# Attention fronts by blocks, key spreading between maxima, and experts on gate-scaled tokens with gates spread by DMA

**Trace summary.** One profiled execution on the slowest core, in us unless ns is written; L12 is line 12 of the kernel. 1 busy time (PEld: TensorE's weight loads), 2 busy tenths in 40 slices (PEclk: granted clock), 3 DMA queues, 4 the chain that ended last, 5 costly groups with the idle time before them and its releaser, 6 DMA issues. The chain is left out here.

```text
span 1859.0 us, 25976 instructions
## 1 busy us (share of the span) xinstructions
PE 1690.6 (91%) x10028; PEld 806.8 (43%) x10028; DVE 1301.7 (70%) x1856; ACT 1173.7 (63%) x2406; POOL 176.6 (10%) x165
## 2 busy tenths in 40 slices
PE   6699999999999999757899999999885898799998
PEld 4233333333333333245444444455553565345443
DVE  4988888888888887048888677575464466355654
ACT  5078888888888888733477777777545554333432
POOL 1000000000000000110000010111344000100100
PEclk9599999999999999878799999999988799799999
DMA  2000000000000000010000000000000001000000
GB/s 95 0 1 1 1 1 1 1 1 1 1 1 1 1 1 1 1 46 0 1 1 1 1 1 1 1 2 1 1 1 1 12 1 63 27 1 6 6 1 12
DMA packets 4811, 13.87 MB, mean 7 GB/s; under 512 B 360, under 2 KB 2416, under 8 KB 4336
## 3 DMA queue, kind: packets, MB, share of 16 engines
q1 hardware_dynamic: 4688, 12.21, 2.0%
HBM read 11.16 MB, written 1.05 MB: 7 GB/s over the span
## 5 line engine op out<-in xcount | busy, mean ns | idle before, releaser
L636 DVE TENSOR_REDUCE a_part_max<-a_ps 128x2 f32<-128x1024 f32 x512 | 602.1, 1221 | 83.7 <-PE a_ps L495 82.9
L621 ACT ACTIVATE a_probs<-a_ps 128x512 f32<-128x512 f32 x1024 | 532.8, 614 | 127.9 <-PE a_ps L553 125.5
L636 DVE TENSOR_REDUCE f_part_max<-f_ps 128x2 f32<-128x1024 f32 (+3 forms) x320 | 327.4, 1061 | 121.7 <-PE f_ps L495 65.4
L553 PE MATMUL a_ps<-a_q_shift,a_KA 64*128 64x512 f32 x1024 | 365.8, 446 | 3.6 <-POOL a_q_shift L476 2.4
L621 ACT ACTIVATE f_probs<-f_ps 128x512 f32<-128x512 f32 (+3 forms) x640 | 300.3, 538 | 99.0 <-PE f_ps L553 47.9
L495 PE MATMUL a_ps<-a_KA,a_q_open 64*128 64x512 f32 x1024 | 285.2, 485 | 13.9 <-DVE a_part_max L636 13.1
L553 PEld LDWEIGHTS a_ps<-a_q_shift,a_KA 64*128 64x128 f32 x1024 | 166.6, 186 | 288.6 <-ACT a_probs L621 274.1
L571 PE MATMUL a_psO<-a_probs,a_VA 128*32 128x512 f32 x2048 | 274.3, 608 | 3.9 <-ACT a_probs L621 3.9
L553 PE MATMUL f_ps<-f_q_shift,f_KA 64*128 64x512 f32 (+3 forms) x640 | 223.0, 434 | 4.8 <-ACT f_probs L621 2.2
L495 PE MATMUL f_ps<-f_KA,f_q_open 64*128 64x512 f32 (+3 forms) x640 | 175.2, 452 | 17.0 <-DVE f_part_max L636 16.2
L553 PEld LDWEIGHTS f_ps<-f_q_shift,f_KA 64*128 64x128 f32 x640 | 106.7, 188 | 148.8 <-ACT f_probs L621 138.7
(11 more groups left out here) (322 smaller groups left out, 1783.2 us busy)
## 6 DMA issues: line engine op xcount, KB each, us to landing
experts_w<-in_experts SPq DMA_DIRECT2D x1, 3264.0 KB, 12.9
W<-in_weights SPq DMA_DIRECT2D x1, 2086.0 KB, 10.5
out<-X SPq DMA_DIRECT2D x4, 256.0 KB, 2.3
select<-in_select SPq DMA_DIRECT2D x1, 768.0 KB, 14.2
K<-in_consts SPq DMA_DIRECT2D x1, 644.0 KB, 7.1
R<-in_rows SPq DMA_DIRECT2D x1, 530.0 KB, 6.1
mx_conv_rows<-in_conv_rows SPq DMA_DIRECT2D x1, 512.0 KB, 3.8
X<-in_x SPq DMA_DIRECT2D x1, 0.5 KB, 6.4
```

Source lines behind the costliest of these rows:

```text
L553: mm = pe.matmul(bank(r)[:, lo:512], g.KA[rows, 2 * n + jp, P * s:P * s + P], q_shift[rows, u % 2, jp, lo:512], start=True, stop=not diag)
L621: nc.scalar.activation(probs[:, st % 2, j, lo:512], bank(r)[:, lo:512], ACT.Exp, scale=SCALE).then_inc(ring_read, 1)
L636: dve.tensor_reduce(part_max[:, 4 * q + 2 * jp:4 * q + 2 * jp + 2, c], ps1[:, k % 2, :, 0:b - a], AX_X, ALU.max).then_inc(max_read, 1)
```

**Starting point.**

| what | us |
|---|---|
| time, median of 3 | 1860.68 (1858.16 to 1862.31) |
| the profiled execution, time / span | 1860.77 / 1859.0 |
| PE busy | 1690.6 (91%) |
| DVE busy | 1301.7 (70%) |
| ACT busy | 1173.7 (63%) |
| POOL busy | 176.6 (10%) |
| DMA moved | 13.87 MB |

**Computes.**

```python
x = _layernorm(x + attention(x))                  # 16 heads of 8, no mask
x = _layernorm(x + block(x))                      # rope, causal attention, layer norm, then:
    gates = softmax(x1 @ gate_w.T + gate_b); _, top_idx = top_k(gates, 2)     # 2 of 8 experts
    expert_outputs = einsum('bsd,efd->bsef', x1, expert_w) + expert_b
    moe_out = sum(take_along_axis(expert_outputs, top_idx) * top_gates)
x = _layernorm(x + mixer(x))                      # state space mixer, then a gated MLP of 344
x = _layernorm(x + experts(x))                    # 16 experts, 8 chosen by sigmoid scores, one shared
    h = silu(einsum('bsd,eid->bsei', x, w_gate)) * einsum('bsd,eid->bsei', x, w_up)
    y = einsum('bsed,bse->bsd', einsum('bsei,edi->bsed', h, w_down), combine) + shared(x)
```

**Patch.**

1. The projection stage becomes `front_stage`: it works by blocks, makes all keys and the first block of queries, and leaves out the second ScalarE eviction (VectorE adds the bias itself). Key spreading and values move into the first unit of the attention stage, between its maxima; other blocks' queries are projected later in the attention stage. The first attention's tail (`tail`) is put into the second attention's front, and the rope tables load at its start.
2. Two-of-eight experts: turned tokens are multiplied by the expert's gate, spread over partitions, and all experts of a block are summed in one PSUM bank. The gates are spread by a store to DRAM and a broadcasting load.
3. Last stage: the gates are spread by the same kind of store and load; the selection matmul and its three-part splitting go. Routing of the next block moves two experts earlier.
4. Weights from "fg" on load at the start of the second attention's tail, not with the first inputs; two norms' powers are taken in one operation.

```diff
-            sp.dma_start(g.W[:], aps["weights"]).then_inc(loaded, 16)
+            sp.dma_start(g.W[:], aps["weights"][:, 0:W_LATER]).then_inc(loaded, 16)
...
-def project_stage(g, pre, wq, wk, wv, bq, bk, bv, rope):
+def front_stage(g, pre, wq, wk, bq, bk, first, rope, tail=None, eps=1e-5):
...
+                heads(0)
+                for b in range(NB):
+                    turn_a(b)
+                    if b + 1 < NB:
+                        heads(b + 1)
+                    if b >= 2:
+                        turn_r(b - 2)
+                        project(("k", b - 2))
+                    project_out(b)
+                    if b:
+                        turn_x(b - 1)
+                turn_r(NB - 2)
+                project(("k", NB - 2))
+                turn_x(NB - 1)
+                turn_r(NB - 1)
+                project(("k", NB - 1))
+                project(("q", first))
...
+                    dve.scalar_tensor_tensor(out=dst[:, 1, cols(b)], in0=slot[one], scalar=g.c(bk if kind == "k" else bq),
+                                             in1=cut[:, i % 2, :].bitcast(F32), op0=ALU.add, op1=ALU.subtract).then_inc(low_in, 1)
...
-        out, late = [("query", 0, jp) for jp in range(2)], []
+        out, late = [("query", 0, 0), ("spread", 0, 0), ("spread", 0, 1)], []
+        held = [("spread", 0, 2), ("spread", 0, 3), ("query", 0, 1)] + [("spread", 1, b) for b in range(NB)]
+        held += [("spread", n, b) for n in range(2, 4) for b in range(NB)] + [("value", b) for b in range(NB)]
+        held += [("spread", n, b) for n in range(4, NP) for b in range(NB)]
...
                 out.append(one)
+                if u == 0:
+                    n = len(held) - (len(held) * (len(mine) - 1 - x)) // (len(mine) - x)
+                    out += held[:n]
+                    held = held[n:]
...
+                if x == len(mine) // 2 and u % NG == 2 and u + 2 < len(self.units):
+                    out.append(("late", self.units[u + 2][0]))
...
+                def spread(one):
+
+                    _, n, b = one
+                    bank = ring_slot(one)
+                    for part in range(2):
+                        mm = pe.matmul(bank, g.k_spread[:, part, P * n:P * n + P],
+                                       g.k_parts[:, part, 512 * b:512 * b + 512], start=(part == 0), stop=(part == 1))
+                    mm.then_inc(ring_ps, 1)
...
+                def value(one):
+
+                    bank = ring_slot(one)
+                    for x in range(4):
+                        t = 4 * one[1] + x
+                        pe.matmul(bank[:, P * x:P * x + P], tokens[:, P * t:P * t + P], g.w(wv), start=True, stop=False)
+                        mm = pe.matmul(bank[:, P * x:P * x + P], g.k("ident"), g.r(bv), start=False, stop=True)
+                    mm.then_inc(ring_ps, 1)
...
+                sp.dma_start(g.W2[:], g.aps["weights"][:, W_LATER:W_N]).then_inc(w2_in, 16)
...
+                for b in range(NB):
+                    sp.wait_ge(ct_sb, b + 1)
+                    sp.dma_start(g.e2_rows[b], combT[:, b % 2, :]).then_inc(c_out, 16)
+                    sp.wait_ge(c_out, 16 * b + 16)
+                    if b >= 2:
+                        sp.wait_ge(hid_done, NE * (b - 1))
+                    for half in range(2):
+                        sp.dma_start(c_all[:, b % 2, 4 * half:4 * half + 4, :],
+                                     g.e2_rows[b, 4 * half:4 * half + 4].partition_broadcast(P)).then_inc(c_in[2 * (b % 2) + half], 16)
...
+                def expert(b, e):
+
+                    k = NE * b + e
+                    pe.wait_ge(hid_done, k + 1)
+                    pe.matmul(ps[:, b % 2, :], g.w("fe")[:, P * e:P * e + P], hid[:, k % 3, :],
+                              start=False, stop=(e == NE - 1)).then_inc(hid_used, 1)
...
-                def add_scaled(t):
-
-                    i = t % 4
-                    pe.wait_ge(e_scaled, ACT_E * (t + 1))
-                    for e in range(ACT_E):
-                        mm = pe.matmul(ps[:, 7, P * i:P * i + P], g.k("ident"), scaled[:, t % 2, e, :],
-                                       start=False, stop=(i == 3 and e == ACT_E - 1))
-                    mm.then_inc(s_added, 1)
...
+                    dve.tensor_tensor(hid[:, k % 3, :], X1T[:, b, :], c_all[:, b % 2, e, :], ALU.mult).then_inc(hid_done, 1)
...
                 for b in range(NB):
+                    sp.wait_ge(c_sb, b + 1)
+                    sp.dma_start(g.c_rows[b], cT[:, b % 2, :]).then_inc(c_out, 16)
+                    sp.wait_ge(c_out, 16 * b + 16)
+                    if b >= 2:
+                        sp.wait_ge(h_done, NX * (b - 1))
+                    for e in range(0, RE, 4):
+                        sp.dma_start(c_all[:, b % 2, e:e + 4, :],
+                                     g.c_rows[b, e:e + 4].partition_broadcast(P)).then_inc(c_in[e // 4], 16)
...
-                    if x:
-                        if x == 1:
-                            pe.wait_ge(c_done, 5 * b + 5)
-                        if k == 1:
-                            pe.wait_ge(sel_in, 1)
-                        pe.wait_ge(h_done, k)
-                        pe.matmul(ps[:, 4, :], sel[:, P * e:P * e + P], cparts[:, b % 2, :],
-                                  start=True, stop=True).then_inc(c_ps, 1)
...
-                    dve.tensor_tensor(h, p, ps[:, 4, :], ALU.mult).then_inc(h_done, 1)
+                    dve.tensor_tensor(h, p, c_all[:, b % 2, order[x], :], ALU.mult).then_inc(h_done, 1)
```

More of the change, by code:

```diff
@@ L117, in w @@
         a, b = W_COLS[name]
+        if a >= W_LATER:
+            return self.W2[0:rows, a - W_LATER:b - W_LATER]
         return self.W[0:rows, a:b]
@@ new lines, in front_stage @@
+        if rope:
+            trig, cs_done, sw_left, sw_right, roped = S_("rope_tables"), S_("rope_cos"), S_("rope_left"), S_("rope_right"), S_("roped")
+        if tail:
+            bias_in, rstd1, o_ps, inv_done, a_done = (g.sem("a_out_" + x) for x in ("bias_in", "rstd", "heads", "inv", "values"))
+            at_ps, at_sb, wo_ps, y_done, stepped = (g.sem("a_out_" + x) for x in ("turned", "copied", "wo_ps", "y", "stats_step"))
+            var1, nb1, applied1 = (g.sem("a_out_" + x) for x in ("var", "minus_mean", "applied"))
@@ new lines, in front_stage @@
+        blk = lambda t, b: t[:, 4 * b:4 * b + 4, :]
+        four = lambda v: v.rearrange("p (q e) -> p q e", e=E)
+        cols = lambda b: slice(512 * b, 512 * b + 512)
+        turned, source = (g.OT[:, 0, :], g.XQ) if rope else (g.XQ, g.XQ)
+        kq = [("k", b) for b in range(NB)]
+        kq.insert(NB if tail else 2, ("q", first))
+        items, banks = [], (6, 7) if tail else tuple(range(8))
+        if tail:
+            for b in range(NB):
+                items += [("x", b)]
+                if b:
+                    items += [("r", b - 1), ("k", b - 1)]
+            items += [("r", NB - 1), ("k", NB - 1), ("q", first)]
+            order = [("x", 0), ("r", 0), ("k", 0), ("x", 1)]
+            items = [("x", 0)]
+            for b in range(1, NB):
+                items += [("r", b - 1), ("k", b - 1), ("x", b)]
+            items += [("r", NB - 1), ("k", NB - 1), ("q", first)]
+        else:
+            items = [("x", 0), ("x", 1), ("k", 0), ("x", 2), ("k", 1), ("q", first), ("x", 3), ("k", 2), ("k", 3)]
@@ L212, in project_stage @@
+        slot = {one: ps[:, banks[k % len(banks)], :] for k, one in enumerate(items)}
         with nc.Block() as block:
@@ new lines, in _ @@
+                if tail:
+                    for b in range(NB):
+                        pool.tensor_tensor(blk(Y, b), blk(g.X, b), over_tiles(g.r(bo), 4), ALU.add).then_inc(bias_in, 1)
+                pool.memset(g.k_spread[:].bitcast(F32), 0.0).then_inc(sel_clear, 1)
+                pool.memset(g.VA[:], 1.0).then_inc(v_ones, 1)
+                if not tail:
+                    return
+                for b in range(NB + 1):
+                    if b < NB:
+                        pool.wait_ge(var1, b + 1)
+                        pool.tensor_tensor(rstd[:, b, :], var[:, b, :], g.half[:, 0:4], ALU.pow).then_inc(rstd1, 1)
+                    if b:
+                        rope_left(b - 1)
@@ new lines, in turn_r, with project @@
+                def turn_r(b):
+                    bank = open_slot(("r", b))
+                    pe.wait_ge(roped, b + 1)
+                    for i in range(4):
+                        mm = pe.transpose(bank[:, P * i:P * i + P], XR[:, 4 * b + i, :], g.k("ident"))
+                    mm.then_inc(xrt_ps, 1)
+                def project(one):
+                    bank = open_slot(one)
+                    kind, b = one
+                    if rope:
+                        pe.wait_ge(xrt_sb, b + 1)
+                    else:
+                        pe.wait_ge(xt_sb, b + 1)
+                    pe.matmul(bank, g.w(wk if kind == "k" else wq), source[:, cols(b)], start=True, stop=True).then_inc(qk_ps, 1)
```

(117 more changed lines are left out.)

619 lines of the change are left out of this document (322 added, 297 removed).

**Effect.** Run time went down by 1.0%.

The changed kernel takes 1841.45 us (median of four, 1840.01 to 1842.52), the kernel before 1860.43 us (four, 1858.16 to 1862.31): a ratio of 0.9898 with a 95% interval of 0.9881 to 0.9915. That is 19 us faster; 62 were forecast. The profiled execution spans 1840.1 us (before 1859.0).

What follows compares the result with a forecast made beforehand. VectorE was taken to limit the attentions' first maxima, TensorE the attentions, two-of-eight experts and, nearly always busy, the last stage; 1860.7 - 37 (fronts) - 5 (experts) - 20 (last stage) = about 1799 us, 1775 to 1828 eight times in ten.

Steps and rivals of the forecast that it cites:

- 30 us in all: Second attention's front: rope tables load under the first attention's tail; tail, rotation and projection overlap by blocks; estimated 30 us.
- 15 + 30 - 8 = 37: Both attention fronts together, -37 us, with late queries putting about 4 us into each attention.
- a gain of about 15 us: First attention's front: about 8 us gained of key spreading's 15, some 7 more from shorter projections and smaller first load.
- 46 us instead of 39: First maxima of each attention, with key spreading and values run between them: 46 us expected instead of 39.
- 23 maxima, 15 spreading, 8 values: TensorE's work during the first maxima: about 23 us of maxima, 15 of spreading, some 8 of values.
- 4 us to be paid for each attention: Late queries put about 4 us into each TensorE-bound attention.
- The two-of-eight experts, -5 us: TensorE-limited expert stage: identity adds and ScalarE scalings go, gates pass through DRAM first and TensorE cools; -5 us.
- The last stage, -20 us: Last stage, TensorE nearly always busy: the 64 gate-spreading matmuls, 24.4 us, vanish; -20 us.
- The 4 us to be paid for the first block's way through DRAM: Last stage: only the first block's gate round trip through DRAM should show, about 4 us.
- The strongest other side: Gates late in every expert-stage block, some 60 us; fronts gain nothing at low clock; about 1880 us; slower given 0.03.

**Why the prediction was right in its direction and wrong in its size.**

The main cause of the outcome: the change made three stretches shorter by 43.0 us (the first attention's front 16.9, the work between the two attentions 14.5, the last stage 11.6) and the others longer by 24.1, because part of the work was not removed but moved into stretches that TensorE or a chain of short operations already filled, and because the front between the attentions, which was to give most, kept its idle time (TensorE's 26.5 us became 29.5): it is held up in part by the order in which each engine's program takes the blocks. The forecast was -62 us; the spans differ by -18.9.

1. The front between the attentions, "30 us in all", failed, and is the largest miss. By the forecast's sum (15 + 30 - 8 = 37) these 30 us are a gain; they were an estimate without a working. The stretch became 14.5 us shorter, and 6.6 went back in the first maxima: 7.9 us gained. The step that failed is that tail, rotation and projection would overlap by blocks once the rope tables load earlier. The tables did come earlier: the 12.2 us that VectorE's rotation waited for them are gone. But TensorE was idle for 26.5 of 78.1 us in this stretch before and for 29.5 of 63.6 after, so what was gained is the work that left it, and other waits took the place of the load. Busy time does not bind the new stretch: in 33.9 us between its first and last normalisation TensorE was busy 15.6, VectorE 12.8, ScalarE 11.4, GpSimd 9.5 us, at a granted clock of 0.70. Each block's norm stood behind the key split of an earlier block in VectorE's program, and that split behind a chain through GpSimd, VectorE, TensorE and ScalarE. Putting the norm first in the programs of VectorE, ScalarE and TensorE, and nothing else, brought the step from block to block from 11.3 to 7.6 us, the stretch from 63.6 to 56.2 and the kernel down by 9.4 us (1834.13 us). That is shown, and it explains 7.4 of the 22.1 us that this term and the second attention's first maxima missed. The rest stays open: 15.2 us before the first normalisation and 18.3 behind the last one, at clock 0.89 and 0.59, read as a chain of one block at either end, with nothing to overlap with, and two of the rotation's three products, which moved from VectorE to GpSimd, keep VectorE waiting for 11.2 us in the four blocks; no run changed either, or told what the low clock costs.

2. The first attention's front, a gain of about 15 us with the slower first unit taken off, was right: 16.9. Its reasons hold too, in sum: the spreading left the stretch ahead of the maxima (first maximum at 27.9 instead of 50.3 us), and what it took from there came back as a slower first unit.

3. The first unit's maxima, "46 us instead of 39", were sized well in sum: the way from first maximum to first exponential grew by 5.5 and 6.6 us, forecast 7, and TensorE was busy 46.8 and 47.7 us in it, forecast 46. The terms behind the 46 (23 maxima, 15 spreading, 8 values) are not shown: in the first attention TensorE was busy 19.1 us with maxima, 21.2 with spreading and 12.8 with values, and these overlap, so part of the fit is luck. The granted clock there went from 0.54 and 0.58 to 0.97 and 0.95, from near the lower of its two levels (1.2 GHz) to near the upper (2.4 GHz), as TensorE now had spreading and values to do between scores (busy 31.2 of 44.3 us before, 46.8 of 49.8 after, first attention). VectorE no longer sets the pace where values are interleaved: leaving the value bias out brought its maxima from 2.4 to 1.5 us apart and the kernel to 1833.30 us.

4. Late queries (the other blocks' queries, projected inside the attention), 4 us to be paid for each attention, were right in mechanism and a little small: leaving them out shortened the two attentions' loops by 6.1 and 3.9 us, 10.0 in sum where 8 were forecast, and the kernel took 1831.93 us. Their price is TensorE's, in stretches that it fills to 98.7 and 98.1%; moving VectorE's share of them elsewhere changed nothing (1845.09 us).

5. The two-of-eight experts, -5 us, failed in sign: +4.4. That TensorE limited them (busy 52.9 of 57.0 us there before) and that identity adds and scalings were worth removing held: from first expert matmul to last mixture 46.1 us instead of 56.9. The step that failed is that only the gates' way through DRAM and a cooler TensorE would be paid for that. The old kernel needed no gate until an expert's output was there, so TensorE computed experts while VectorE chose them. With the gate ahead of the matmul, TensorE cannot start before the choice: 46.8 us after the last exponential instead of 34.7. The gates' store and load ran beside the choice for the other tiles and ended with it: VectorE did not idle ahead of the first product, which came 0.26 us after the start of the last operation of the choice. With the old form put back this stretch fell from 115.1 to 111.2 us and the state space behind it from 133.3 to 131.6 (the kernel took 1837.96 us, 5.5 less, with intervals that overlap a little).

6. The last stage, -20 us, was right in mechanism, and the term was mis-sized: 11.6. The 24.4 us of the selection matmul were busy time of pipelined instructions. On the chain each of them occupies 0.22 us, so 64 are 14 us, and the stage's TensorE time fell by 11.6 with idle time unchanged (33.0 and 33.1 us). The 4 us to be paid for the first block's way through DRAM do not show as waits. The old stage put back alone cost 10.6 us (1854.07 us). The 2.4 us between 14 and 11.6 were not told apart. The Trainium skill, "Perfetto Trace Analysis", section "Identifying the Most-Contended Engine", says that the busy share of matmuls is a poor measure of how close a kernel is to its limit, because pipelined instructions look smaller in the trace. That busy time misleads this trace confirms, but the other way round: 24.4 us busy against 11.6 gained. The Trainium skill, "TensorE: Matmul & The Clock Gate", section "Wait — 56ns, not 53.3ns?", gives 215.7 ns from start to start for matmuls of 512 columns at the upper clock; the chain's 0.22 us, read at a granted clock of 1.00, agrees.

7. The strongest other side, gates late in every block of both expert stages and a TensorE that stays at the low clock in the fronts, came only in part. The wait for the last stage's gates is 0.6 us in sum, though DMA traffic rose from 13.87 to 38.42 MB, and the first units ran at clock 0.97 and 0.95. The front between the attentions did stay low: its mean granted clock was 0.74, before 0.80, and it gained all the same.

The miss by terms, in us: work between the attentions with the second's first maxima 22.1, two-of-eight 9.4, last stage 8.4, late queries 3.7 (11.7 by the two loops instead of 8), state space 1.4 that had no term, less 1.9 that the first attention's front gave beyond forecast (16.9 against 15): 22.1 + 9.4 + 8.4 + 3.7 + 1.4 - 1.9 = 43.1, the distance from -62 to -18.9.

**What to carry to other kernels.**

Price a matmul that is taken out of a full stream by its distance from start to start on the chain, not by its mean in the profile, and price work that is moved by the engine that is full where it lands. Where no engine is busy for half of a stretch, overlap by blocks can hang on the order in each engine's program: find the short operation that was ready long before it ran, and look at what stands ahead of it. A factor that is moved from behind a matmul to ahead of it also moves the chain that makes the factor ahead of the matmul.

**What the runs showed of the hardware.**

VectorE's product of two operands in SBUF, 128x512, takes 688 ns in the median, and 1711 ns at most, in the two-of-eight experts. The tile's view and the timelines of VectorE and GpSimd show such a place, and one where a smaller GpSimd operation runs beside two products:

```profile
L1348 DVE TENSOR_TENSOR e_hid<-e_X1T,e_c_all x32: 680/688/1711, 1362.4 to 1403.9; 128x512 f32<-128x512 f32 x32
...
1379.10 1.29 DVE L1348 TENSOR_TENSOR e_hid<-e_X1T,e_c_all 128x512 f32<-128x512 f32 x2
1379.26 1.40 POOL L1153 TENSOR_TENSOR f_rstd<-f_var,minus_half 128x4 f32<-128x4 f32 x1 [27.50 <-DVE f_var L934]
...
1382.62 1.27 POOL L1173 TENSOR_TENSOR f_Y<-f_Y,R 128x512 f32<-128x512 f32 x1 [1.96 <-ACT f_Y L948]
1382.72 1.71 DVE L1348 TENSOR_TENSOR e_hid<-e_X1T,e_c_all 128x512 f32<-128x512 f32 x1
```

The product that starts 0.10 us after a GpSimd addition of 128x512 takes 1.71 us, about 1.0 more than the median; a second one, which starts 0.12 us after such an addition, takes 1.70 (at 1394.01). The two products beside GpSimd's power of 128x4 take 1.29 us together, no longer than elsewhere, and the power takes 1.40 us where its median is 1.02. The Trainium skill, "SBUF — State Buffer", section "🔬 SBUF: two separate sides", says that VectorE operations with two SBUF operands and GpSimd operations that read SBUF hold a shared pair of ports in turn, each for its whole instruction. For the addition this trace agrees, as the product ends 0.54 us after it; for the small power it does not, as the second product is not held up until the power ends. No run took either away by itself.

A broadcasting load of 1024 KB from DRAM lands in a median of 5.5 us in the two-of-eight experts and 8.5 us in the last stage, behind a store of 16 or 32 KB; both stand beside busy engines without a wait worth naming.
